# Last layers by halves of the rows, seven banks on ScalarE in tiles 0 to 8, a low half between gathers, and wider spacing of chunks 3 and 4

## What was changed

Tiles 0 to 8 chain banks 0 to 2 and scale banks 3 to 9 on ScalarE; the periods up to tile 9 have a new order. The products and passes of chunks 3 and 4 are put at other slots (`SOON_MULTIPLY_AT`, `SOON_AT`). The low half of chunk 5's first split product is made after the second gather of its period instead of after the last. The dense layers are computed for rows 0 to 127 and 128 to 255 apart; layer 2 is now computed transposed, with its bias and ReLU on ScalarE (the last quarter on VectorE), and the last layer as matmuls against W_top3. Uses of `NF`, `NW` and `WIDE[0]` elsewhere follow the counts of each tile in the same way as in `chain_step`.

```diff
-NF = sum(FIELD0[n + 1] - FIELD0[n] for n in CHAIN)
-NW = len(WIDE)
+EARLY = 9
+EARLY_CHAIN = [0, 1, 2]
+EARLY_WIDE = [3, 4, 5, 6, 7, 8, 9]
...
+EARLY_PERIOD = "WCWWCWWCWWCW"
 LAST_PERIOD = [4, 6, 7, 5, 8, 9]
...
-    return CHAIN if t < NT - 1 else LAST_CHAIN
+    return EARLY_CHAIN if t < EARLY else CHAIN if t < NT - 1 else LAST_CHAIN
 def wide_of(t):
-    return WIDE if t < NT - 1 else LAST_WIDE
+    return EARLY_WIDE if t < EARLY else WIDE if t < NT - 1 else LAST_WIDE
+def fields_of(t, n):
+    return sum(FIELD0[i + 1] - FIELD0[i] for i in chain_of(t) if i < n)
+FIELDS0 = [sum(fields_of(i, NB) for i in range(t)) for t in range(NT + 1)]
+WIDES0 = [sum(len(wide_of(i)) for i in range(t)) for t in range(NT + 1)]
...
-    chain = [(p, n) for n in CHAIN]
-    wide = [(p - 1, n) for n in WIDE] if p > 0 else []
-    for kind in PERIOD:
+    chain = [(p, n) for n in chain_of(p) if n in CHAIN]
+    wide = [(p - 1, n) for n in wide_of(p - 1)] if p > 0 else []
+    for kind in EARLY_PERIOD if p <= EARLY else PERIOD:
         of = chain if kind == "C" else wide
...
-H1_BANK = [X1, (NS - 6) % RING]
-H2_BANK = [(NS - 3) % RING, (NS - 4) % RING]
-Y_BANK = (NS - 5) % RING
+H1_BANK = [[X1] * 4, [(NS - 6) % RING] * 2 + [(NS - 5) % RING] * 2]
+H2_BANK = [[(NS - 3) % RING] * 2, [(NS - 4) % RING, (NS - 2) % RING]]
+Y_BANK = [(NS - 1) % RING, X1]
...
 MULTIPLY_AT = [0, 4, 8, 12, 16, 20, 24]
+SOON_MULTIPLY_AT = [-4, 1, 5, 9, 13, 17, 21]
+SOON_AT = [3, 7, 11, 15, 20, 25, 29]
 FIRST_ORDER, FIRST_AT = [0, 1, 2, 3, 4, 5, 6], [6, 10, 14, 18, 22, 26, 30]
 SPLIT_ORDER, SPLIT_AT = [0, 2, 1, 3, 4, 5, 6], [9, 11, 14, 17, 24, 27, 30]
...
-LAYER1_AT = [SLOT0[NT - 3] + 2, SLOT0[NT - 2] + 2]
+LAYER1_AT = [SLOT0[NT - 3] + 2, SLOT0[NT - 3] + 5, SLOT0[NT - 2] + 2, SLOT0[NT - 2] + 5]
...
-            plan("multiply", NEXT_MULTIPLY_AT[e] if q == 0 else at(MULTIPLY_AT[e]), (q + 1, e))
+            plan("multiply", NEXT_MULTIPLY_AT[e] if q == 0 else at((MULTIPLY_AT if q == 1 else SOON_MULTIPLY_AT)[e]), (q + 1, e))
...
-        plan("low_pair_last" if q + 1 == FIRST else "low_pair_first", TILE0[q], (q + 1, HALVES[0]))
+        plan("low_pair_between" if q + 1 == FIRST else "low_pair_first", TILE0[q], (q + 1, HALVES[0]))
         plan("low_pair_first", TILE0[q] + 2, (q + 1, HALVES[1]))
-    ats = NEXT_AT if q == 0 else [at(k) for k in (FIRST_AT if q + 1 < FIRST else SPLIT_AT if q + 1 == FIRST else SPREAD_AT)]
+    ats = NEXT_AT if q == 0 else [at(k) for k in (FIRST_AT if q == 1 else SOON_AT if q + 1 < FIRST else SPLIT_AT if q + 1 == FIRST else SPREAD_AT)]
...
-            return t * NF + FIELD0[n] - FIELD0[CHAIN[0]] + b
+            return FIELDS0[t] + fields_of(t, n) + b
...
                     gather(c, c + 1)
+                    if i == 1:
+                        for q, e in due("low_pair_between", p):
+                            low_pair(q, e)
...
-                for q, e in due("low_pair_last", p):
-                    low_pair(q, e)
...
-            def relu_h1():
-                act.wait_ge(h1_sum, 1)
-                act.activation(h1[:, 0:N1 // 2, :], ps[:, H1_BANK[0], :].rearrange("p (i b) -> p i b", i=N1 // 2),
-                               ACT.Relu).then_inc(h1_set, 1)
+            def relu_h1(k):
+                n = N1 if k == 0 else N1 // 2
+                act.wait_ge(h1_sum, k + 1)
+                act.activation(h1[:, 0:n, k * MR:(k + 1) * MR],
+                               ps[:, H1_BANK[k][0], 0:n * MR].rearrange("p (i b) -> p i b", i=n), ACT.Relu).then_inc(h1_set, 1)
+            def relu_h2(k, o):
+                act.wait_ge(h2_sum, 1 if k == 0 else 2)
+                act.activation(h2[:, o, k * MR:(k + 1) * MR], ps[:, H2_BANK[k][o], o * MR:(o + 1) * MR], ACT.Relu,
+                               bias=bt2s[:, o:o + 1]).then_inc(h2_set, 1)
...
-            relu_h1()
+            relu_h1(0)
+            for o in range(N2):
+                relu_h2(0, o)
+            relu_h1(1)
+            relu_h2(1, 0)
...
-            def score(k):
-                dve.wait_ge(h2_sum, k + 1)
-                dve.scalar_tensor_tensor(out=h2[:, k, :], in0=ps[:, H2_BANK[k], 0:H2], scalar=0.0, in1=wt3s[:, :], op0=ALU.max,
-                                         op1=ALU.mult, accum_out=y[:, k:k + 1]).then_inc(y_set, 1)
-            def copy_row():
-                dve.wait_ge(y_turned, NM)
-                dve.tensor_copy(y_row[:, :], ps[0:1, Y_BANK, 0:ROWS_PER_CORE]).then_inc(y_row_set, 1)
+            def relu_h2(k, o):
+                dve.wait_ge(h2_sum, 3)
+                dve.tensor_scalar(h2[:, o, k * MR:(k + 1) * MR], ps[:, H2_BANK[k][o], o * MR:(o + 1) * MR], bt2s[:, o:o + 1], 0.0,
+                                  ALU.add, ALU.max).then_inc(h2_rest_set, 1)
+            def copy_row(k):
+                dve.wait_ge(y_sum, k + 1)
+                dve.tensor_copy(y_row[:, k * MR:(k + 1) * MR], ps[0:1, Y_BANK[k], 0:MR]).then_inc(y_row_set, 1)
...
-            dve.wait_ge(h1_sum, 2)
-            half = ps[:, H1_BANK[1], :].rearrange("p (i b) -> p i b", i=N1 // 2)
-            dve.tensor_scalar(h1[:, N1 // 2:N1, :], half, 0.0, None, ALU.max).then_inc(h1_rest_set, 1)
-            for k in range(NM):
-                score(k)
-            copy_row()
+            dve.wait_ge(h1_sum, 3)
+            half = ps[:, H1_BANK[1][-1], N1 // 2 * MR:N1 * MR].rearrange("p (i b) -> p i b", i=N1 // 2)
+            dve.tensor_scalar(h1[:, N1 // 2:N1, MR:2 * MR], half, 0.0, None, ALU.max).then_inc(h1_rest_set, 1)
+            copy_row(0)
+            relu_h2(1, 1)
+            copy_row(1)
...
-            def first_layer(m):
-                at = m % 2 * ROWS_PER_CORE
-                return ps[:, H1_BANK[m // 2], at:at + ROWS_PER_CORE]
-            def layer1_z1(m):
-                pe.matmul(first_layer(m), wt1s[:, 0, m * P:(m + 1) * P], z1t[:, :], start=(m % 2 == 0), stop=False)
-                pe.matmul(first_layer(m), wt1s[0:DN, 2, m * P:(m + 1) * P], dts[:, :], start=False, stop=False)
-            def layer1_z2(m, r0, r1):
-                last = m % 2 == 1 and r1 == ROWS_PER_CORE
-                mm = pe.matmul(first_layer(m)[:, r0:r1], wt1s[:, 1, m * P:(m + 1) * P], z2t[:, r0:r1], start=False, stop=last)
+            def layer1_z1(k, m):
+                dst = ps[:, H1_BANK[k][m], m * MR:(m + 1) * MR]
+                first = m == 0 or H1_BANK[k][m] != H1_BANK[k][m - 1]
+                pe.matmul(dst, wt1s[:, 0, m * P:(m + 1) * P], z1t[:, k * MR:(k + 1) * MR], start=first, stop=False)
+                pe.matmul(dst, wt1s[0:DN, 2, m * P:(m + 1) * P], dts[:, k * MR:(k + 1) * MR], start=False, stop=False)
+            def layer1_z2(k, m, r0, r1):
+                last = r1 == (k + 1) * MR and (m == N1 - 1 or H1_BANK[k][m] != H1_BANK[k][m + 1])
+                dst = ps[:, H1_BANK[k][m], m * MR + r0 - k * MR:m * MR + r1 - k * MR]
+                mm = pe.matmul(dst, wt1s[:, 1, m * P:(m + 1) * P], z2t[:, r0:r1], start=False, stop=last)
                 if last:
                     mm.then_inc(h1_sum, 1)
-            def layer2_bias(k):
-                pe.matmul(ps[:, H2_BANK[k], 0:H2], dts[0:1, 0:MR], bt2s[:, :], start=True, stop=False)
-            def layer2(k, i):
-                mm = pe.matmul(ps[:, H2_BANK[k], 0:H2], h1[:, i, k * MR:(k + 1) * MR], wt2s[:, i, :], start=False,
-                               stop=(i == N1 - 1))
-                if i == N1 - 1:
+            def layer2(k, o):
+                for i in range(N1):
+                    if k == 1 and i == N1 // 2:
+                        pe.wait_ge(h1_rest_set, 1)
+                    mm = pe.matmul(ps[:, H2_BANK[k][o], o * MR:(o + 1) * MR], wt2s[:, i, o * P:(o + 1) * P],
+                                   h1[:, i, k * MR:(k + 1) * MR], start=(i == 0), stop=(i == N1 - 1))
+                if k == 1 or o == N2 - 1:
                     mm.then_inc(h2_sum, 1)
-            def turn_y(k):
-                pe.wait_ge(y_set, k + 1)
-                pe.matmul(ps[0:1, Y_BANK, k * MR:(k + 1) * MR], y[:, k:k + 1], ident[:, :], start=True,
-                          stop=True).then_inc(y_turned, 1)
+            def score(k):
+                for o in range(N2):
+                    if k == 1 and o == 1:
+                        pe.wait_ge(h2_rest_set, 1)
+                    else:
+                        pe.wait_ge(h2_set, k * N2 + o + 1)
+                    mm = pe.matmul(ps[0:1, Y_BANK[k], 0:MR], wt3s[:, o:o + 1], h2[:, o, k * MR:(k + 1) * MR], start=(o == 0),
+                                   stop=(o == N2 - 1))
+                mm.then_inc(y_sum, 1)
...
-                    layer1_z1(m)
-            wait_consumed(NS - 6)
-            for m in range(len(LAYER1_AT), N1):
-                layer1_z1(m)
+                    layer1_z1(0, m)
             pe.wait_ge(z2_set, 1)
             for m in range(N1):
-                layer1_z2(m, 0, KNOWN)
+                layer1_z2(0, m, 0, MR)
+            wait_consumed(NS - 5)
+            for m in range(N1):
+                layer1_z1(1, m)
```

(66 more changed lines are left out.)

## What the kernel has to compute

```python
e = stack([tbl_f[ids[:, f]] for f in range(39)], axis=1)      # [B, 39, 16]
def _cin_layer(x0, xk, W, b):
    out = einsum('bhd,bmd,shm->bsd', xk, x0, W) + b[None, :, None]
    return relu(out)
x1 = _cin_layer(e, e, W1, b1)                                 # [B, 128, 16]
x2 = _cin_layer(e, x1, W2, b2)                                # [B, 128, 16]
z = concatenate([x1.sum(axis=-1), x2.sum(axis=-1)], axis=-1)  # [B, 256]
h = concatenate([z, dense_ctx], axis=1)                       # [B, 272]
h = maximum(h @ W_top1 + b_top1, 0)                           # 512
h = maximum(h @ W_top2 + b_top2, 0)                           # 256
y = h @ W_top3                                                # [B, 1]
```

## The kernel as it stood

| what | value |
|---|---|
| time, median of 3 runs | 338.52 us (338.13 to 341.43) |
| the profiled execution's own time / its span | 335.87 us / 334.1 us (slowest core) |
| spans of the 8 cores | 329.4 to 334.1 us |
| busy: TensorE, VectorE, ScalarE, GpSimd | 313.6, 286.4, 238.1, 189.8 us |
| L680, VectorE, one step of a chained bank | 343 ns each, 131 of them from 36 to 125 us |
| L692, VectorE, the sum of a wide bank | 683 ns each |
| L579, ScalarE, the scaling of a wide bank | eight in 2.16 us where they follow one another |
| L890, L891, L894, TensorE, the three matmuls of a bank | 0.23 us each in the chain of waits |

### Its profile

The page is one execution under the profiler, slowest core; times in us unless marked ns, Lnnn a source line. Parts: engine busy times, 40 slices in busy tenths (PEclk is TensorE's granted clock), DMA queues, the critical chain, the costliest instruction groups (busy, mean ns, idle before and its releaser), DMA issues.

```text
span 334.1 us, 5005 instructions; the slowest of 8 cores (329.4 to 334.1 us)
## 1 busy us (share of the span) xinstructions
PE 313.6 (94%) x1318; PEld 234.0 (70%) x1318; DVE 286.4 (86%) x758; ACT 238.1 (71%) x844; POOL 189.8 (57%) x204
## 2 busy tenths in 40 slices
PE   8978899798999899999989998999989998999997
PEld 3655778576667577777767776777767775778765
DVE  3559998899979968999989988998899988999962
ACT  1345656778468767978878888778887888878930
POOL 6848566655655897978686886787343520111110
PEclk9999999799999999999999999999999999999997
DMA  7444324015028004100410033000500000000000
GB/s 186 116 139 85 70 37 81 5 27 154 6 59 254 19 5 131 47 4 5 117 60 6 3 81 95 4 6 22 154 2 2 0 2 0 0 2 2 0 0 0
DMA packets 14209, 16.59 MB, mean 50 GB/s; under 512 B 4057, under 2 KB 9290, under 8 KB 14181
## 3 DMA queue, kind: packets, MB, share of 16 engines
q1 hardware_dynamic: 11301, 15.59, 16.8%
q0 software_dynamic: 2880, 0.69, 3.0%
HBM read 15.00 MB, written 1.26 MB: 49 GB/s over the span
## 4 chain that ended last, share of the span: by engine, by line
PE 68%; POOL 7%; ACT 7%; DVE 6%; issue 6%; DMA 3%; SPq 2%; DVEq 0%; ACTq 0%; POOLq 0%
PE ps L890 18%; PE ps L894 17%; PE ps L891 16%; PE ps L802 9%; POOL emb L443 5%; ACT ps L579 5%; DVE lanes L692 2%; DVE lanes L680 2%; PE ps L839 2%; SPq L393 1%; DMA fac<-fields 1%; POOL pair L461 1%; PE ps L814 1%; DMA fields<-emb 1%; ACT x1h L524 1%
## 5 line engine op out<-in xcount | busy, mean ns | idle before, releaser
L579 ACT ACTIVATE ps<-ps,x 128x128 f32<-128x128 f32 x760 | 209.3, 364 | 64.4 <-PE ps L894 53.6
L890 PE MATMUL ps<-w2h,x1h 128*128 128x512 f32 (+1 forms) x320 | 146.0, 456 | 9.7 <-DVE lanes L692 6.7
L692 DVE TENSOR_TENSOR lanes<-ps,lanes 128x512 f32<-128x512 f32 x190 | 129.8, 683 | 12.0 <-ACT ps L579 6.3
L894 PE MATMUL ps<-w2h,x1l 128*128 128x512 f32 (+1 forms) x320 | 124.4, 389 | 0.9 <-DVE x1l L629 0.9
L891 PE MATMUL ps<-w2l,x1h 128*128 128x512 f32 (+1 forms) x320 | 124.0, 387 | 0.0
L443 POOL DMA_INDIRECT emb<-table,rows x90 | 94.9, 1055 | 35.2 <-issue 19.9
L680 DVE SCALAR_TENSOR_TENSOR lanes<-ps,x,lanes 128x128 f32<-128x128 f32 x360 | 101.2, 341 | 7.3 <-PE ps L894 6.7
L890 PEld LDWEIGHTS ps<-w2h,x1h 128*128 128x128 f32 x320 | 60.4, 189 | 35.0 <-DVE lanes L692 13.5
L891 PEld LDWEIGHTS ps<-w2l,x1h 128*128 128x128 f32 x320 | 60.6, 189 | 15.7 <-issue 7.7
L894 PEld LDWEIGHTS ps<-w2h,x1l 128*128 128x128 f32 x320 | 60.3, 189 | 14.1 <-DVE x1l L629 1.5
L474 POOL TENSOR_TENSOR lanes<-lanes 128x256 f32<-128x256 f32 x31 | 22.8, 734 | 81.8 <-DVE lanes L692 80.8
(11 more groups left out here) (60 smaller groups left out, 125.2 us busy)
## 6 DMA issues: line engine op xcount, KB each, us to landing
fac<-fields SPq DMA_DIRECT2D x30, 234.0 KB
w2f<-w SPq DMA_DIRECT2D x4, 512.0 KB
fac<-fields SPq DMA_DIRECT2D x15, 117.0 KB
emb<-table,rows POOLq DMA_INDIRECT x90
fields<-emb SPq DMA_DIRECT2D x18, 53.6 KB
wt1s<-wt SPq DMA_DIRECT2D x1, 512.0 KB
wt2s<-wt SPq DMA_DIRECT2D x1, 512.0 KB
flat<-fields SPq DMA_DIRECT2D x6, 78.0 KB
```

Source lines behind the costliest of these rows:

```text
L579: act.activation(lane, lane, ACT.Copy, scale=x0[:, t, m:m + 1]).then_inc(scaled, 1)
L692: dve.tensor_tensor(own, bank(s), own, ALU.add).then_inc(added, 1)
L890: pe.matmul(dst, hi, w2h[:, w], start=True, stop=False)
L894: pe.matmul(dst, lo, w2h[:, w], start=False, stop=True).then_inc(bank_full, 1)
```

## Expected

TensorE was taken to bound the kernel almost everywhere. Gains of 1.5 + 1.8 + 1.7 - 0.7 = 4.3 us, plus 1.0 us at the end, gave 338.5 - 5.3 = 333.2 us, range 330.0 to 337.5.

## Timing with the edit

Slower: a run takes 1.2% more time than it did.

| what | before | changed |
|---|---|---|
| time, median | 338.13 us (5 runs) | 342.61 us (5 runs, 339.0 to 344.31) |
| ratio to before, 95% interval | | 1.0118 (1.0059 to 1.0176) |
| the profiled execution's own time / its span | 335.87 / 334.1 us | 341.8 / 339.9 us |
| spans of the 8 cores | 329.4 to 334.1 us | 333.2 to 339.9 us |

A forecast was written before the change was run, and what follows sets the result against it.

The forecast's parts named there:

- So the 2.1 us of waits for sums should mostly go.: Tiles 0 to 8, 36 to 125 us: TensorE's waits for VectorE's sums over banks mostly vanish, 1.5 us in the forecast sum.
- 0.69 us a tile: VectorE, tiles 0 to 8: four steps of 0.343 us leave, one sum of 0.683 us comes; some 6 us over nine tiles.
- 0.7 us back: Start of the kernel: tile 0 keeps three banks ahead of tile 1, not four, so chunk 1 is needed earlier; 0.7 us lost.
- Half of the 3.6 us: TensorE's waits for VectorE's products, 36 to 125 us: earlier products and earlier, wider-spaced passes take half, 1.8 us gained.
- its 1.7 us goes: TensorE's wait for the low half of one product: made after two gathers instead of four, some 2.5 us earlier; 1.7 us gained.
- 1.0 us gained: End of the kernel: half of layer 2 goes ahead, less the delay from first-layer products in twice as many pieces; 1.0 us gained.
- The 5.42 us of layer 2 that the forecast halved: Layer 2 of both halves after all rows were known; only half of it, 2.4 to 3 us, was to stand at the end.
- after bank 123 TensorE is full and carries any shift to the end: After 120 us TensorE hardly idles, so the 4.3 us gained earlier on its path was to be kept.
- The other side, that ScalarE falls behind and the time is 342 us,: Tiles 2 to 8: ScalarE lags, six-bank ring holds TensorE up 0.8 us a tile; slower by over 1% given 0.07.

## Afterwards

### Why the prediction was wrong

**The main cause of the slowdown is the seventh bank on ScalarE in tiles 0 to 8.** Added alone to the kernel before, it made it slower by 1.8% (interval 1.004 to 1.0319), and the last bank ended at 320.5 us, as in the changed kernel (320.4), where the kernel before has 316.5. With all of the change but this bank, the last bank ended at 316.4 us. That kernel was still slower than the one before, by 0.8% (1.0016 to 1.0138), so the bank is not all of it: in its trace two cores took 16.6 us from the last bank to the result, where others took 11.8. It is not the clock alone either: where the mean clock of a core was 1.00, the median span was 331.9 us with the change (10 spans), 330.3 us with the change but this bank (15) and 329.2 us before (35).

Part by part, at the full clock, from the first bank to the last and with the end added, the account is this. The seventh bank was to gain 1.5 us and give 0.7 back, and alone it lost 3.1 us. The spacing and the low half were to gain 3.5 us, and together they gained nothing. The last layers were to gain 1.0 us and lost about 0.3.

**The failing step is: "So the 2.1 us of waits for sums should mostly go."** VectorE's freed time, taken as 0.69 us a tile, was counted as time of TensorE. The 0.69 us was too much to begin with: the four steps of a bank were priced at 0.343 us each, but take 1.11 us together, which leaves 0.43 us a tile, and chains and wide sums together fell by some 3 us and not 6. And the sum of a wide bank can't start before ScalarE has scaled four pieces, so that VectorE waited there instead: for ScalarE 1.9 us between 37 and 145 us before, 8.5 us in the changed kernel (core 6 of each). TensorE's waits for sums went from 1.0 to 2.8 us on the same cores. With the seventh bank in tiles 2 to 8 alone, and the places of x1 as before, the kernel was still slower by 1.47% (1.0098 to 1.0196), every stretch of 20 or 30 banks in which it ran was longer by 0.2 to 0.65 us on a core at the full clock, and TensorE was idle for 7.8 us between banks 12 and 123, not 6.0.

ScalarE was not full over either stretch (33.7 us busy of the 40 from 40 to 80 us, 18.2 of the 20 from 100 to 120 us). What did change is how late the moved bank came back: in tiles 2 to 8 bank 3 was free 1.9 us after its last matmul before, and 3.6 us with the bank on ScalarE in these tiles (core 6 and core 0, neither with a fall of the clock there), while the mean over the banks there stayed at 2.5 us. That this delay is what makes TensorE idle fits the rows but is not shown alone: the order of the banks in a period changed with their number, and the two were not tried apart.

**Chunk 1, "0.7 us back": the stretch grew by 1.0 us, but not by this alone.** The time between banks 12 and 33 rose from 19.25 to 20.26 us. One bank fewer stood ahead of chunk 1, and the ReLU of x1 was now behind a wide bank in ScalarE's order, 1.05 us of wait on TensorE. But with tiles 0 and 1 left as before the stretch still took 19.81 us, and with them in the change banks 0 to 12 came 0.42 us sooner, so chunk 1 as such cost next to nothing. A second place was not foreseen at all: near 135 us TensorE waited 1.17 us for a sum at chunk 5, since the slots of a chunk are worked out from where its first bank stands, and that moved by one. Putting that one back recovered 0.97 us of the 3.1; moving only the ReLU of chunk 1 forward turned its wait into one for VectorE's low half and recovered 0.3. The Trainium skill, "TensorE: Matmul & The Clock Gate", Part 1, says that ScalarE's and VectorE's queues keep strictly to the order of issue; the trace agrees: with the seventh bank alone, x1's ReLU began at 37.18 us behind a wide bank's scalings, though its passes had ended near 35.3 us.

**"Half of the 3.6 us" for the products did not come.** Spacing and low half alone gave 1.0021 (0.9973 to 1.007), no difference that can be measured. The products were moved forward, and the passes with them, so the distance between a product and its pass grew by a slot at most (three slots before, three to four now). TensorE's wait for the first product of chunk 4 was 1.30 us before, 1.40 us with the seventh bank alone, 1.47 us with spacing and low half alone, and 2.16 us with the whole change; around this product the clock fell on seven of eight cores (to a mean of 0.57 to 0.73 from 80 to 84 us), on none before. In the kernel before, though, it had fallen on three of eight near 62 us, beside waits of 1.03 to 1.26 us for the first product of chunk 3. With this one product two slots earlier (and the places of x1 mended) the wait was 0.74 us, and no core fell there.

**The low half, "its 1.7 us goes": it went, and 1.2 us of it was waited for the next product of GpSimd.** What comes first on GpSimd delays the next there too.

**The last layers, 1.0 us gained: about 0.3 us lost on a core at the full clock.** From the last bank to the result 12.3 us became 11.8; but four pieces of 128 columns stood among the banks where two of 256 had, and that cost 0.8 us. It had been looked for as a delay after the last bank, not before. The 5.42 us of layer 2 that the forecast halved was also read on a core whose clock had fallen (a mean of 0.73 from 324 to 328 us); at the full clock layer 2 took 3.73 us, and now 2.00 us of it stand at the end. Halving the columns of a matmul did not halve its time: 0.41 us a pair for 128 columns, 0.62 us for 256. The Trainium skill, "TensorE: Matmul & The Clock Gate", Part 2, says that a weight load takes as long for 32 rows as for 128, as its columns count; the trace agrees, pairs of loads of 17 rows took 0.29 us and of 128 rows 0.30 us. In the traced execution the stretch took 16.6 us on two cores whose clock fell to 0.50, and they were the two slowest. Alone, the last layers gave 1.0046 (0.9965 to 1.0126).

**Right was that after bank 123 TensorE is full and carries any shift to the end:** banks 123 to 290 take 147.4 to 147.9 us in all nine kernels, the 0.4 us being the first of the pieces of the last layers.

**The other side, that ScalarE falls behind and the time is 342 us,** came true in its time and in its engine, which is luck in part: the cost was 0.1 to 0.3 us a tile and not 0.8, with the place of x1 of chunk 5, the last layers and the clock making up the rest.

What stays open: at the full clock the changed kernel loses 3.7 us over the banks (294.86 against 291.12 us, the least stretch of eight cores each time), and regains 0.5 us after them, but the median time rose by 4.5 us. With the seventh bank, cores whose clock had fallen once or twice lost more than others did: with the bank in tiles 2 to 8 alone, a core with one fall at 84 us needed 297.9 us from the first bank to the last, a core with none 293.6, where the kernel before has 291.3 with none and 295.1 with three falls. Waits of 1.5 to 2.1 us for products stood beside the fall; which makes which was not tried.

### What to carry to other kernels

Work taken from an engine shortened nothing here, as the wait only moved on: before moving a bank from VectorE to ScalarE, read VectorE's waits for ScalarE, not only the busy shares. Price a step of a series by what the series takes, divided by its steps, and not by the mean length of one, which counts overlaps twice. When a schedule is worked out from slot numbers, compare, after any change in the order, what stands in each queue directly ahead of the few short instructions that a whole chunk waits for. Moving the products together with their passes gained nothing; one product moved by itself cut its wait by 1.4 us, of which its stretch gained 0.36.

### What the runs showed of the hardware

The clock of TensorE fell to its lower level, 1.2 GHz, beside idle time and without it. In the changed kernel it did so on seven of eight cores around the product for which TensorE had stood idle for 2.15 to 2.17 us (the eighth had waited 2.36 us and kept its clock), and on none with 0.74 us (and 1.00 us later) in that place; in the kernel before it did so on three of eight around a product waited for by 1.03 to 1.26 us. So the length of the wait alone does not tell which core falls. And on core 0 of the changed kernel it fell near 325 us while TensorE was busy in 4.00 of 4.00 us with short matmuls of 8 to 128 columns, each with its own weight load, and stayed there for some 10 us; six other cores ran the same matmuls at 2.4 GHz. The Trainium skill, "TensorE: Matmul & The Clock Gate", Part 1, says that the throttled state is the default and that activity releases it. The seven cores that fell beside an idle stretch fit this, the eighth does not show it, and in the second case the busy share of the trace does not tell the cores apart. Other falls, near 23, 42 and 116 us, were not looked into.

A measure by single banks was much sharper than the time: the smallest of eight cores over a stretch repeated within 0.05 us between kernels that are alike there (147.44 to 147.46 us in five), while the times of one kernel spread over 5 us and more.
